# Two attentions, a mixture of experts and a masked feed-forward on one core: loops unrolled, first loads issued earlier, and eight of sixteen output tiles worked on inside the second attention

## The diff under test

**Prepare and a0's first loads.** The tile that holds a0's stacked queries, the tile of split parts and the semaphores of both are made before `prepare` and live through a0. Behind the third batch's writes SP waits for the landing of batch 0's and issues the twelve loads of a0's first two steps. The wait at the end of `prepare` is gone; instead, a0's loads of a batch wait for that batch's writes.

**Loops.** `emit` writes out all steps in both attentions, for all engines.

**Route.** Normalising moves from DVE to ACT (slot 4), as scale times x plus an offset, for which DVE has a new small operation. Copying the logits moves to ACT (slot 7), and what DVE did with them in slot 7 is done in slot 8.

**FirstGroup.** A new class is a second side job of a1. For tiles 0 to 7, the first two groups, turning, Wo, addition and statistics are done there, each tile over five slots: PE turns and ACT copies in the first, Wo in the third, DVE adds in the fourth and takes statistics in the fifth. The tiles start in slot 1 of steps 6, 8 and 10, and in slots 97, 103, 109, 115 and 121 (8 x step + slot). Group 0 goes on: means in step 14, root and normalising in step 15, turning and the router in step 16, closing in step 17, masks in step 18. `finish` starts with group 0's hidden layer; group 1 has only means, root and normalising left, and is turned and routed behind it as before; groups 2 and 3 are as before.

```diff
 prepare:
-                for b in range(BATCH - 2):
+                for b in range(BATCH):
                     write(b, b % 2)
-                for u in range(2):
-                    write(BATCH - 2 + u, u)
-                for u in range(2):
-                    sp.wait_ge(written[u], 16 * KINDS * (BATCH // 2))
+                    if b == 2:
+                        sp.wait_ge(written[0], 16 * KINDS)
+                        for part in range(2):
+                            load_stacks(sp, k.q0_stack, k.k0_stack, k.qst0, k.kst, k.stack0_in, 0, part)
 attention, SP's load:
+                    if causal or not (isinstance(i, int) and i == 0 and u < 2):
+                        if not causal and part == 0:
+                            sp.wait_ge(k.stacks_written[u // 2], 16 * KINDS * (i + 1))
+                        load_stacks(sp, q_stack, k_stack, qst, kst, stack_in, b, u)
 attention, emit:
-            for i in range(1 + side.lag):
-                for u in range(4):
-                    step((i, u))
-            with eng.Fori(1 + side.lag, last) as i:
-                for u in range(4):
-                    step((i, u))
-            for i in range(last, STEPS // 4 + 1):
+            for i in range(STEPS // 4 + 1):
                 for u in range(4):
                     step((i, u))
 Route, DVE:
-            for j in range(2):
-                nc.vector.tensor_scalar(self.rows[:, u, j, 0:D], self.tile(i, u, j), self.moments[:, j, 0:1],
-                                        self.rstd[:, j:j + 1].bitcast(F32), ALU.subtract, ALU.mult).then_inc(self.xn_ready, 1)
-        elif slot == 7:
-            dve.wait_ge(self.logits_ready, m + 1)
-            nc.vector.tensor_copy(self.logits[:], self.logits_ps()).then_inc(own, 1)
+            nc.vector.scalar_tensor_tensor(self.offset[:], self.moments[:, :, 0], -1.0, self.rstd[:].bitcast(F32),
+                                           ALU.mult, ALU.mult).then_inc(self.offset_ready, 1)
+        elif slot == 8:
+            dve.wait_ge(self.logits_copied, m + 1)
 Route, ACT:
+        if slot == 4:
+            act.wait_ge(self.offset_ready, 2 * i + u + 1)
...
+            for j in range(2):
+                self.nc.scalar.activation(self.rows[:, u, j, 0:D], self.tile(i, u, j), ACT.Identity, bias=self.offset[:, j:j + 1],
+                                          scale=self.rstd[:, j:j + 1].bitcast(F32)).then_inc(self.xn_ready, 1)
+        elif slot == 7:
+            act.wait_ge(self.logits_ready, 2 * i + u + 1)
+            self.nc.scalar.copy(self.logits[:], self.logits_ps()).then_inc(self.logits_copied, 1)
 FirstGroup:
+TILE_SLOTS = [HSTEP * n + 1 for n in (6, 8, 10)] + [HSTEP * 12 + 1 + 6 * j for j in range(5)]
...
+    def sync(self, sp, n):
...
+        if n == 3:
+            load(self.wo, "wo", self.early_in)
+        if n == 4:
+            load(self.router, "router", self.early_in)
+            sp.dma_start(self.router_b[:], self.k.dram["router_b"].to_broadcast([P, BLOCKS])).then_inc(self.early_in, 16)
+        if n == 16:
+            for tile, name in ((self.w1, "w1"), (self.b1, "b1"), (self.spread, "c_spread"), (self.w2, "w2")):
+                load(tile, name, self.w_in)
+            sp.dma_start(self.b2[:], self.k.dram["b2"].to_broadcast([P, D])).then_inc(self.w_in, 16)
...
+    def tensor(self, pe, n, s):
+        j, place = self.place(n, s)
+        if place == 0:
+            self.turn_attention(pe, j)
+        if place == 2:
+            self.attention_wo(pe, j)
+        if n == 16 and s in (1, 4):
+            self.turn_pair(pe, s // 4)
+        if n == 16 and s == 6:
+            self.route(pe)
+        if n == 18 and s == 0:
+            self.turn_masks(pe)
...
+    def scalar(self, act, n, s):
+        j, place = self.place(n, s)
+        if place == 0:
+            self.copy_attention(act, j)
+        if n == 16 and s in (2, 4):
+            self.copy_pair(act, s // 4)
+        if n == 18 and s == 1:
+            self.copy_masks(act)
...
+    def vector(self, dve, n, s):
+        j, place = self.place(n, s)
+        if place == 3:
+            self.add(dve, j)
+        if place == 4:
+            self.statistics(dve, j)
+        if n == 14 and s == 7:
+            self.mean(dve)
+        if n == 15 and s < 4:
+            self.root(dve, s)
+        if n == 15 and 4 <= s < 8:
+            self.normalise(dve, s - 4)
+        if n == 17 and s == 0:
+            dve.wait_ge(self.early_in, 16 * EARLY)
+            self.close(dve)
 finish, PE:
-                pe.wait_ge(wo_in, 16)
-                for j in range(GT):
-                    turn_attention(0, j)
-                    attention_wo(0, j)
-                for j in range(GT):
-                    turn(0, j)
                 pe.wait_ge(w_in, 16 * LOADS)
-                route_group(0)
-                turn_masks(0)
                 for f in range(GROUPS):
...
                         hidden(f, m)
-                        if ahead and 1 <= m <= GT:
+                        if ahead and g > 1 and 1 <= m <= GT:
                             attention_wo(g, m - 1)
-                        if ahead and m < GT:
+                        if ahead and g > 1 and m < GT:
                             turn_attention(g, m)
```

330 lines of the change are left out of this document (221 added, 109 removed).

## The program it belongs to

```python
# 1: attention to ctx, 16 heads of 16, no projections
h = layernorm(x)
x = x + softmax(split(h) @ split(ctx).T / sqrt(256)) @ split(ctx)
# 2: 64 experts, each token goes to its best 8
h = layernorm(x)
w, ids = top_k(softmax(h @ gate_w.T), 8);  w = w / (w.sum() + 1e-20)
x = x + sum_e w_e * (silu(h @ w_gate[e].T) * (h @ w_up[e].T)) @ w_down[e].T
# 3: causal attention, queries from x, keys and values from ctx
h = layernorm(x)
x = x + (causal_attention(h @ Wq.T, ctx @ Wk.T, ctx @ Wv.T)) @ Wo.T
# 4: feed-forward of 1024, of whose 16 blocks of 64 each token keeps the best 4
h = layernorm(x)
mask = repeat(top_4_of_16(h @ router_w.T + router_b), 64)
x = x + (relu(h @ w1.T + b1) * mask) @ w2.T + b2
```

## The kernel as it stood

| | us |
|---|---|
| median of 3 runs (lowest, highest) | 1119.69 (1116.52, 1126.0) |
| the profiled execution, its time | 1117.19 |
| its span in the profile | 1115.3 |
| PE, DVE, POOL, ACT busy, share of the span | 83%, 54%, 47%, 33% |
| `prepare` ends, a0 begins | about 53 |
| first gather of the experts | 299.99 |
| a1's steps begin | about 775 |
| PE's last instruction of a1 | 930.20 |

### Its profile

The page is one execution under the profiler, slowest core; times in us unless marked ns, Lnnn a source line. Parts: engine busy times, 40 slices in busy tenths (PEclk is TensorE's granted clock), DMA queues, the critical chain, the costliest instruction groups (busy, mean ns, idle before and its releaser), DMA issues. The chain is left out here.

```text
span 1115.3 us, 21575 instructions
## 1 busy us (share of the span) xinstructions
PE 929.7 (83%) x5686; PEld 629.2 (56%) x5686; DVE 600.6 (54%) x1805; ACT 365.2 (33%) x893; POOL 526.1 (47%) x511
## 2 busy tenths in 40 slices
PE   1178787768099999999999999917888996799998
PEld 1135444447067777777777777614666764465665
DVE  6568989977044444444444444445887751233220
ACT  3426545533022222222222222211555662212211
POOL 5400667776567777777777777504425000111010
PEclk9999989999599999999999999966999997699999
DMA  6565454204366566666666766366776422000000
GB/s 217 176 161 146 86 115 91 41 26 149 113 197 219 179 212 196 210 195 203 197 216 204 216 220 222 104 252 207 227 218 183 130 63 92 0 15 10 15 19 19
DMA packets 78863, 160.69 MB, mean 144 GB/s; under 512 B 18448, under 2 KB 44048, under 8 KB 76480
## 3 DMA queue, kind: packets, MB, share of 16 engines
q1 hardware_dynamic: 59264, 112.23, 34.3%
q0 software_dynamic: 19520, 47.41, 13.7%
HBM read 118.09 MB, written 41.22 MB: 143 GB/s over the span
## 5 line engine op out<-in xcount | busy, mean ns | idle before, releaser
L1306 PE MATMUL ex_ps<-ex_w_gu,ex_rows_t 128*128 x640 | 261.2, 490 | 0.5 <-ACT ex_rows_t L1373 0.5
L1273 POOL DMA_INDIRECT expert_outs<-ex_result,slot_places x160 | 157.4, 984 | 69.2 <-DVE ex_result L1419 57.3
L1268 POOL DMA_INDIRECT ex_rows<-moe_rows,slot_tokens x160 | 153.9, 962 | 54.2 <-issue 48.8
L886 POOL DMA_INDIRECT expert_lists<-rt_number,rt_idx x128 | 124.5, 973 | 104.6 <-DVE rt_idx L993 61.8
L1325 PE MATMUL ex_ps<-ex_w_down,ex_hidden_t 96*128 x640 | 166.6, 382 | 1.0 <-DVE ex_hidden_t L1411 1.0
L621 ACT ACTIVATE a_probs<-a_ps 128x512 f32<-128x512 f32 (+1 forms) x256 | 133.4, 541 | 88.5 <-PE a_ps L483 47.3
L1379 ACT ACTIVATE ex_act_g<-ex_ps 128x192 f32<-128x192 f32 x160 | 53.0, 331 | 320.7 <-PE ex_ps L1306 320.7
L466 PE MATMUL a_ps<-stacked_keys,a_qst 96*128 96x256 bf16 (+1 forms) x512 | 108.5, 284 | 46.7 <-DMA stacked_keys<-k_stack 21.6
L1419 DVE TENSOR_SCALAR ex_result<-ex_ps,ex_rows 128x256 f32<-128x256 f32 x160 | 77.4, 484 | 93.5 <-PE ex_ps L1325 93.5
L1306 PEld LDWEIGHTS ex_ps<-ex_w_gu,ex_rows_t 128*128 128x128 f32 x640 | 109.9, 192 | 10.1 <-issue 1.9
L1325 PEld LDWEIGHTS ex_ps<-ex_w_down,ex_hidden_t 96*128 96x128 f32 x640 | 108.3, 189 | 12.1 <-issue 2.3
(11 more groups left out here) (223 smaller groups left out, 1398.4 us busy)
## 6 DMA issues: line engine op xcount, KB each, us to landing
ex_w_gu<-in_w_gu_dram SPq DMA_DIRECT2D x64, 384.0 KB, 3.4
gathered<-expert_outs SPq DMA_DIRECT2D x16, 1024.0 KB, 5.7
ex_w_down<-in_w_down_dram SPq DMA_DIRECT2D x64, 192.0 KB, 4.0
a_qst<-q_stack SPq DMA_DIRECT2D x32, 192.0 KB, 3.9
stacked_keys<-k_stack SPq DMA_DIRECT2D x32, 192.0 KB, 4.0
a_qst<-q_stack SPq DMA_DIRECT2D x32, 128.0 KB, 3.8
stacked_keys<-k_stack SPq DMA_DIRECT2D x32, 128.0 KB, 3.8
k_stack<-split_parts SPq DMA_DIRECT2D x8, 384.0 KB, 2.6
```

The source lines that it names most:

```text
L886: nc.gpsimd.indirect_dma_start(k.lists, bass.IndirectOffsetOnAxis(ap=self.idx[:, t, s:s + 1], axis=0), self.number[:, t, s:s + 1], None).t ...
L1268: nc.gpsimd.indirect_dma_start(rows[:, t % R, :], None, k.xn.rearrange("t p d -> (t p) d"), bass.IndirectOffsetOnAxis(ap=k.ids[:, begin + ...
L1273: nc.gpsimd.indirect_dma_start(k.outs, bass.IndirectOffsetOnAxis(ap=k.places[:, begin + t:begin + t + 1], axis=0), result[:, t % R], None) ...
L1306: last = pe.matmul(ps[:, 2 + j % 2, 0:2 * FF], rows_t[:, j % 2, c * P:(c + 1) * P], w_gu[:, bass.ds(ring, 1), c, :].rearrange("p a n -> p ...
```

## Timing with the edit

Run time went down by 2.7%.

| | before | after |
|---|---|---|
| median (lowest, highest) | 1119.85 (1116.52, 1126.0) | 1088.84 (1086.44, 1091.43), 4 runs |
| ratio, 95% interval | | 0.9725 (0.9685 to 0.9765) |
| span of the profiled execution | 1115.3 | 1089.6 |
| first gather of the experts (POOL) | 299.99 | 296.12 |
| last row of PE products of the experts, its start | 726.34 | 721.85 |

What follows compares the result with a forecast made beforehand. Bounds: POOL's scatters in the first attention, PE in the experts, DVE then PE in the second attention, a four-engine chain opening the last part. -13.7 + 13 - 34.2 = -34.9 us gave 1082.3, forecast 1083, range 1070 to 1098.

Steps and rivals of the forecast that it cites:

- rival 1: First attention gains only 4 us instead of 13.7, loads before a write delaying prepare; time 1093, chance 0.12.
- The start of the first attention: Prepare 3 us late, PE's first product at about 54.0 instead of 59.58, masks' product at 65.1 instead of 73.49.
- DVE's relief: First attention: normalisation and logits copy leave DVE, shortening its batches by 1.1 us and reducing POOL's later waits.
- 1.1 us less per batch: First attention: DVE's saving from losing normalisation (0.74) and logits copy (0.29, 0.20 waiting), gaining an operation of some 0.17.
- 9.5 us earlier: First attention: first scatter at about 107.1 instead of 116.6, from 8.4 us of earlier masks and 1.1 of DVE's saving.
- together 13.7: First attention's whole gain in us: 9.5 at the first scatter plus 4.2 from POOL's later waits.
- 4.2 us that POOL's later waits were to lose: First attention: shorter DVE batches and the better start take 4.2 of POOL's 6.9 us of waits behind the first.
- rival 4: Second attention: new waits in steps 12 to 18 drop TensorE's clock, +44 us; time 1126, chance 0.03.
- The second attention: Eight early tiles and group 0's further work make it 12 to 13 us longer; 13 taken, from 8 to 20 or more.
- Rival 2: Second attention: early tiles pay by waits between engines, 23 to 25 us instead of 13; time 1095, chance 0.15.
- work terms: Second attention: three tiles 3 us, five 5.4, means and normalising 2, turning, routing and masks 2.5, loops at most -1.
- The last part: 34.2 us shorter: first hidden matmul 28.7 earlier, Wo out of first hidden stage 4.3, half the low clock's 2.46.

Runs made afterwards that it cites:

- e7: The changed kernel with only the normalisation back on DVE, the copy of the logits staying on ACT; 1080.52 us, ratio 0.9652.
- e10: The changed kernel with normalisation back on DVE and, per batch, eight filler transposes on PE before its wait for normalised rows; 1082.08 us, ratio 0.9663.
- e12: The changed kernel with normalisation back on DVE, eight filler transposes per batch and filler transposes at the second attention's opening; 1079.19 us, ratio 0.9637.
- e1: The changed kernel with the routing's normalisation and copy of the logits both back on DVE; 1085.99 us, ratio 0.967.
- e8: The changed kernel with routing back on DVE and only the first group's four tiles early in the second attention; 1084.02 us, ratio 0.9671.
- e2: The kernel before with both attentions' loops written out and the routing's normalisation and logits copy on ACT; 1119.10 us, ratio 0.9969.
- e3: The kernel before with only the change of prepare: early loads, no wait for writes at its end; 1108.28 us, ratio 0.9889.
- e4: The kernel before with only the loops of both attentions written out; 1117.19 us, ratio 0.9964.
- e11: The changed kernel with 32 and 10 filler transposes on PE at the second attention's opening; 1088.03 us, ratio 0.9702.
- e6: The changed kernel with eight filler transposes on PE per batch before its wait for ACT's normalised rows, ranks wait put ahead; 1078.41 us, ratio 0.9636.
- e5: The kernel before with only eight early tiles, first group and new last part, second attention's loops written out; 1100.59 us, ratio 0.9823.

## Afterwards

### Why the prediction was right or wrong

**The time** lies 6 us above the forecast and within the range, between it and rival 1 (1093), which had the first attention gain 4 instead of 13.7 us, as the profile has it (3.9). That the miss is 6 us and not the 9 of the spans is luck: the profiled execution of before, against which the sum was made, was one of its faster ones.

**The start of the first attention** was right: 3.2 us lost in prepare against 3, first product at 54.02 against 54.0. The masks' product was 1.2 us later than I had it, for the next load's lateness, which I had not looked for. The way that rival 1 gave for its 4 us (loads delaying prepare by 5) was not what happened.

**DVE's relief** is the step that failed: "1.1 us less per batch", "9.5 us earlier", "together 13.7". I priced the normalisation by DVE's time for it, 0.74 us, and took ACT's idle time as cover. But it stands in a chain, DVE, ACT, PE, ACT, and PE works in order: ACT's two operations take 1.09 us, PE waits up to 1.7 us for them, and the clock falls. The sum had two terms here. The 1.1 us at the first scatter came in no kernel: from the turn of the maxima to the first scatter before takes 13.4 us, the change 15.4 to 17.1, and e7, e10 and e12, where DVE is relieved of the copy alone, 13.9. Of the 4.2 us that POOL's later waits were to lose (from 6.9 to 3) e7, e10 and e12 lose 3.0 to 3.5, while in the change they grew to 9.3. So the part of the term that held comes from the copy of the logits, for which PE doesn't wait. That the gather of e7 is 14.2 us before that of before, as if all of the 13.7 had come, is in part the luck of its earlier start; e10 and e12 have 12.2 and 11.2. I used a fall of the clock for rival 4, in the second attention, but not here, where the change itself adds a wait. The trace of before had such falls in this very attention, one from 146.9 on behind a wait of 1.05 us for DVE's normalised rows.

**The Trainium skill's rule** (page "ScalarE: Activation LUTs", section "Rules for kernel authors", additions and products on VectorE) would have given 8.4 us for this stage; by the profile it was 3.9, by e1 without the move 9.7. So the rule had the right side for the normalisation and I the wrong one, though the reason that the runs show is the wait on PE and not the price per element. For the copy of the logits the rule's side was the wrong one: on ACT it gains about 2.5 us between the first and the last scatter (e7 against e1; single profiles, but e10 and e12 against e8 say 3.0 to 3.8). The section "What ACT_TABLE_LOAD costs" of the same page of the Trainium skill, from its figures for an ACTIVATE, gives an estimate of 1.08 us for the two, each with two pointer operands and partly overlapped; the trace has 1.09.

**The second attention** grew by 14.2 us against 13, but not by the sum's terms. From the third turn of the maxima on, the nine kernels with eight early tiles take 138.0 to 140.7 us, and the four without (before, e2, e3, e4) 129.3 to 130.9: 9.4 us by the means, not 14. PE's busy time in 880 to 930 rose from 44.29 to 47.59:

```profile
840.00:860.00 20.00, 17.58 (x218) 13.72 (x218) 17.20 (x51) 11.63 (x29) 8.43 (x4) 1.00 0.80 221
880.00:930.00 50.00, 47.59 (x574) 36.85 (x573) 32.42 (x105) 30.29 (x77) 0.00 (x0) 1.00 0.24 67
```

In both stretches the clock is 1.00, and in the second PE is 95% busy. Rival 4 did not happen in this execution, which is at the lower level for 3.4 us at 814 and then not again before 1090; e8 and e11 have one fall of 3.4 us each near the end of this attention. Rival 2's waits did not come either: PE waits 7.8 us for DVE's maxima, against 8.7 before. The rest, 5.5 us between these two profiles, is in the opening, up to the third turn of the maxima, 73 to 80 us long from one kernel to the next (before 73.0, e6 73.4, the change 78.5, e4 without early tiles 78.9). The second write of the queries lands in 3.8 to 9.5 us there, but in 5.6 in the change and in 6.1 in e12, whose opening is 72.8, so that alone doesn't explain it. Written-out loops and long openings go together in most profiles, but e6 and e12 have written-out loops and short ones. Chance is my reading; it isn't shown. So the 13 us of the sum were met by luck: its work terms were too high by some 4 us, and the opening, which it didn't have, made up for it.

**The last part** was right: 28.7 us as forecast, with 1.64 us of turn for 1.6. Behind it 6.7 instead of 5.5: of the 2.46 us that the low clock cost, all came back, and not half. In e7, e10 and e11, which have the same last part, the clock does fall at its start, and it takes 149.2 us instead of 147.6: there about a third came back.

### What to carry to other kernels

Before an operation is moved to an engine because that one has time, look at who waits for its result: an in-order PE that stood idle for one and a half microseconds lost about as much by its clock as by the wait (1.6 and 1.3 us at the first batch), and eight transposes of nothing put before the wait gave 10 us back by the medians. Move what relieves the engine that decides and that no full engine waits for closely (the copy of the logits), and leave what the next engine is standing at. A long chain for one group at a phase's start is worth starting inside the phase before, even at full price there: by the profiles it cost 9.4 us and gave 35.4, and alone (e5) it made the kernel 20 us faster. And before a difference between two profiles is put down to an edit, look whether it is already there ahead of the edit's first instruction.
